# A step order from a finer model of the engines, and queries and keys kept in the tile of the scores

## The diff under test

Three things change; `STREAMS` stays 4.

1. The durations in `steps_of` are replaced (most by a few per cent; "MX" 0.45 to 0.242, "O" 1.1 to 0.873, "S" 1.15 to 0.97 and 2.1 to 1.9).
2. `schedule()` models more: time between an engine's step and what another sees of it, the cost of changing between the whole and a split PE array, a halved TensorE clock after idle windows, DVE steps that wait while GpSimd runs, the pair of rotary product buffers, and how far ahead of ScalarE the scores may run. It chooses per engine and then takes the earliest start; ties go by a rank with `AGE` 10 for 30, a bias by kind of step and one by sequence, and a number of free banks kept by kind of step in place of `SPARE`.
3. The tiles `qT` and `kT` are gone. Queries, keys, the loaded rows and the small blocks' tiles lie in `E` (the scores' tile) and `VV`. No instruction is added or taken away.

```diff
-PE, DVE, ACTE, POOL = "TensorE", "VectorE", "ScalarE", "GpSimd"
-REACH = {PE: 0.25, DVE: 0.13, ACTE: 0.2, POOL: 0.1}
-TABLE_LOAD = 1.3
-REFILL = 0.1
-AGE = 30.0
-SPARE = 2
-OWN = ("PV", "PJ", "D", "O0", "O1")
-def vec(n):
-    return n / 960 + 0.065
+PE, DVE, ACTE, POOL = ENGINES = "TensorE", "VectorE", "ScalarE", "GpSimd"
+TAIL = {PE: 0.16, DVE: 0.08, ACTE: 0.13, POOL: 0.04}
+SIGHT = {PE: 0.06, DVE: 0.04, ACTE: 0.04, POOL: 0.085}
+OWN_RESULT = 0.03
+REACH = {PE: 0.22, DVE: 0.12, ACTE: 0.17, POOL: 0.12}
+TABLE_LOAD = 1.45
+PORT_SWITCH = 0.04
+FIRST_STEP = 21.0
+WINDOW, PHASE, IDLE_BELOW, BUSY_FROM, HALVED = 3.413, 1.0, 0.4, 0.8, 1.95
+ENTER_TILED = {"row32": 0.094, "row64": 0.094, "col32": 0.12, "col64": 0.1}
+LEAVE_TILED = {"row32": 0.1, "row64": 0.1, "col32": 0.114, "col64": 0.151}
+AGE = 10.0
+TURN = [0, 2, 0, 0, 0, 1, 0, 0, 1, 0, -5, 0, 0, 7, -6, 0]
+AHEAD = {"flat": 4.3, "small": 2.9}
+FAVOUR = {
+    (POOL, "prob", "small"): 112, (POOL, "xb", "flat"): 72, (ACTE, "O", "flat"): 56, (ACTE, "exp", "rope"): -32,
+    (ACTE, "exp", "small"): -44, (PE, "C", "small"): 8, (PE, "D", "ff"): 6, (PE, "HC", "small"): -2,
+    (PE, "PJ", "flat"): -4, (PE, "PT", "small"): 10, (PE, "RS", "small"): 2, (PE, "S", "small"): 20,
+    (PE, "T", "ff"): -6, (PE, "T", "flat"): -94, (PE, "V", "small"): 4, (PE, "VAR", "small"): 2,
+    (DVE, "C", "small"): -48, (DVE, "HC", "small"): 2, (DVE, "VAR", "small"): 2, (DVE, "keys", "small"): 2,
+    (DVE, "max", "rope"): -4, (DVE, "max", "small"): -20, (DVE, "norm", "small"): 138}
+KEEP = {
+    (PE, "C", "small"): 2, (PE, "G", "small"): 1, (PE, "K", "flat"): 1, (PE, "K", "rope"): 2,
+    (PE, "K", "small"): 1, (PE, "MX", "small"): 2, (PE, "O", "flat"): 1, (PE, "PJ", "flat"): 2,
+    (PE, "PJ", "rope"): 1, (PE, "PT", "flat"): 2, (PE, "PT", "rope"): 2, (PE, "PT", "small"): 3,
+    (PE, "Q", "rope"): 2, (PE, "Q", "small"): 2, (PE, "RS", "small"): 3, (PE, "S", "flat"): 2,
+    (PE, "S", "rope"): 2, (PE, "S", "small"): 2, (PE, "T", "ff"): 2, (PE, "T", "small"): 1, (PE, "U0", "ff"): 1,
+    (PE, "V", "flat"): 3, (PE, "V", "rope"): 2, (PE, "V", "small"): 2, (PE, "VAR", "small"): 2}
...
-        add(PE, "S0", 1.15, *ready, fills=("S0", "S1", "S2", "S3"))
+        add(DVE, "V", 0.6, (PE, "V"), empties="V")
+        add(PE, "S0", 0.97, *ready, fills=("S0", "S1", "S2", "S3"))
...
+def tiling_of(key):
+    engine, step, b, _ = key
+    if step[0] == "S":
+        return "row64" if KIND[b] == "flat" else "row32"
+    return "col32" if step[:2] == "MX" else "col64" if step[0] == "O" else "whole"
+def switch(old, new):
+    if old == new:
+        return 0.05 if old == "col64" else 0
+    return LEAVE_TILED.get(old, 0) or ENTER_TILED.get(new, 0)
+def waits_for_port(key):
+    return key[0] == DVE and key[1] in ("norm", "squares", "factors", "heads")
+def kind_of(key):
+    engine, step, b, _ = key
+    return engine, step if step in ("U0", "U1") else step.rstrip("0123"), KIND[b]
+class Clock:
+    def __init__(self):
+        self.busy, self.halved = [0.0] * 4000, [True]
+    def is_halved(self, w):
+        while len(self.halved) <= w:
+            share = self.busy[len(self.halved) - 1] / WINDOW
+            self.halved.append(share < (BUSY_FROM if self.halved[-1] else IDLE_BELOW))
+        return self.halved[w]
+    def run(self, t, work):
+        while work > 1e-12:
+            w = int((t + PHASE) / WINDOW)
+            speed = 1 / HALVED if self.is_halved(w) else 1
+            until = (w + 1) * WINDOW - PHASE
+            can = (until - t) * speed
+            if can >= work:
+                self.busy[w] += work / speed
+                t += work / speed
+                work = 0
+            else:
+                self.busy[w] += until - t
+                work -= can
+                t = until + 1e-9
+        return t
...
-    order = {e: [] for e in (PE, DVE, ACTE, POOL)}
-    free = {e: 0.0 for e in order}
+    index = {key: i for i, key in enumerate(cost)}
+    rank = {key: way[key] - AGE * key[3] + FAVOUR.get(kind_of(key), 0) + TURN[key[3]] for key in cost}
+    keep = {key: KEEP.get(kind_of(key), 0) for key in cost}
+    tiling = {key: tiling_of(key) for key in cost}
+    table_for = {key: table_of(key) for key in cost}
+    port = {key: waits_for_port(key) for key in cost}
+    ahead = {key: AHEAD.get(KIND[key[2]]) if key[0] == PE and key[1][0] == "S" else None for key in cost}
+    turning = {key: KIND[key[2]] == "rope" and key[0] == DVE and key[1] in ("Q0", "Q1", "K0", "K1") for key in cost}
+    order = {e: [] for e in ENGINES}
+    free = {e: FIRST_STEP for e in ENGINES}
     vacant = {i: 0.0 for i in range(BANKS)}
-    end, bank_of, table = {}, {}, "exp"
+    end, bank_of, table, array = {}, {}, "exp", "whole"
+    pool_from = pool_to = 0.0
+    turned, added = 0, []
+    clock = Clock()
     left = {key: len(after[key]) for key in cost}
-    ready = [key for key in cost if not left[key]]
+    ready = {e: [] for e in ENGINES}
     known = {}
-    while ready:
-        best = None
-        for key in ready:
-            e = key[0]
-            if key not in known:
-                known[key] = max([end[a] + (REACH[a[0]] if a[0] != e else 0.0 if e == PE else 0.1)
-                                  for a in after[key]], default=0.0)
-            start, banks = max(free[e], known[key]), []
-            if fills[key]:
-                n = len(fills[key])
-                open_ = [i for i in vacant if vacant[i] is not None]
-                if len(open_) < n or fills[key][0] not in OWN and len(open_) - n < SPARE:
-                    continue
-                banks = sorted(open_, key=lambda i: (vacant[i], i))[:n]
-                start = max(start, vacant[banks[-1]])
-            score = (start, AGE * key[3] - way[key], key)
-            if best is None or score < best[0]:
-                best = (score, key, start, banks)
-        _, key, start, banks = best
-        e, _, b, s = key
-        switch = table_of(key) not in (None, table)
-        table = table_of(key) or table
-        if e == PE and start > free[e] + 0.02:
-            start += REFILL
-        end[key] = free[e] = start + cost[key] + (TABLE_LOAD if switch else 0)
+    def make_ready(key):
+        e = key[0]
+        known[key] = max([end[a] + (SIGHT[e] if a[0] != e else OWN_RESULT if e != PE else -1e9)
+                          for a in after[key]] + [0.0])
+        ready[e].append(key)
+    for key in cost:
+        if not left[key]:
+            make_ready(key)
+    while len(end) < len(cost):
+        choice = None
+        open_ = sorted([i for i in vacant if vacant[i] is not None], key=lambda i: (vacant[i], i))
+        for e in ENGINES:
+            best = None
+            for key in ready[e]:
+                t, n = known[key], len(fills[key])
+                if n:
+                    if len(open_) - n < keep[key]:
+                        continue
+                    if vacant[open_[n - 1]] > 0:
+                        t = max(t, vacant[open_[n - 1]] + SIGHT[PE])
+                if turning[key] and turned >= 2:
+                    if turned - 2 >= len(added):
+                        continue
+                    t = max(t, added[turned - 2] + SIGHT[DVE])
+                if ahead[key] is not None:
+                    t = max(t, free[ACTE] - ahead[key])
+                able = free[e]
+                if e == PE:
+                    able += switch(array, tiling[key])
+                elif e == ACTE and table_for[key] not in (None, table):
+                    able += TABLE_LOAD
+                start = max(able, t)
+                if port[key] and pool_from <= start < pool_to:
+                    start = pool_to + PORT_SWITCH
+                score = (start, -rank[key], index[key])
+                if best is None or score < best[0]:
+                    best = (score, key, start, open_[:n])
+            if best is not None and (choice is None or best[2] < choice[2]):
+                choice = best
+        _, key, start, banks = choice
+        e = key[0]
+        ready[e].remove(key)
+        free[e] = clock.run(start, cost[key]) if e == PE else start + cost[key]
+        end[key] = free[e] + TAIL[e]
         order[e].append(key)
-        ready.remove(key)
+        array = tiling[key] if e == PE else array
+        table = table_for[key] or table
+        if e == POOL:
+            pool_from, pool_to = start, free[e]
+            if key[1] in ("RQ0", "RQ1", "RK0", "RK1"):
+                added.append(end[key])
+        turned += turning[key]
         for unit, i in zip(fills[key], banks):
-            bank_of[b, s, unit] = i
+            bank_of[key[2], key[3], unit] = i
             vacant[i] = None
         if empties[key]:
-            vacant[bank_of[b, s, empties[key]]] = end[key] + REACH[e]
+            vacant[bank_of[key[2], key[3], empties[key]]] = end[key]
         for user in users.get(key, []):
             left[user] -= 1
             if not left[user]:
-                ready.append(user)
```

(139 more changed lines are left out.)

29 lines of the change are left out of this document (11 added, 18 removed).

## What the kernel has to compute

```python
x = L0(x, ...)   # 16 heads of 64 with rotary positions, self and cross; gelu feed-forward
x = L1(x, ...)   # 16 heads of 8, self and cross; gelu (tanh) feed-forward
x = L2(x, ...)   # 16 heads of 64, self and cross; gated gelu feed-forward
x = L3(x, ...)   # 16 heads of 8, keys and queries normalised per head; gated silu feed-forward

# in each attention block, after an adaptive layer norm h of x:
sim = jnp.einsum('bhid,bhjd->bhij', q, k) * scale
attn = jax.nn.softmax(sim, axis=-1)
x = x + jnp.einsum('bhij,bhjd->bhid', attn, v) @ W_out + b_out
```

## Where the time went without the edit

| | |
|---|---|
| time, median of 3 runs | 1689.47 us (1688.17 to 1692.95) |
| profiled execution | 1690.91 us, span 1688.9 us |
| TensorE (PE) busy | 1518.5 us, 90% |
| VectorE (DVE) busy | 1403.1 us, 83% |
| ScalarE (ACT) busy | 1095.0 us, 65% |
| GpSimd (POOL) busy | 911.7 us, 54% |
| mean granted TensorE clock | 0.97 |

### Its profile

One profiled execution on the slowest core, in us unless ns is written; L12 is line 12 of the kernel. 1 busy time (PEld: TensorE's weight loads), 2 busy tenths in 40 slices (PEclk: granted clock), 3 DMA queues, 4 the chain that ended last, 5 costly groups with the idle time before them and its releaser, 6 DMA issues.

```text
span 1688.9 us, 40850 instructions
## 1 busy us (share of the span) xinstructions
PE 1518.5 (90%) x15228; PEld 1196.7 (71%) x15228; DVE 1403.1 (83%) x3745; ACT 1095.0 (65%) x4765; POOL 911.7 (54%) x1028
## 2 busy tenths in 40 slices
PE   6988999999889989999988989999989999989875
PEld 5876777677667777777766767776767778767653
DVE  5878788988997778898898868998898888888864
ACT  1766778657565777756576667766666686775632
POOL 3746454555765546455566646545575664554432
PEclk9999999999999999999999999999999999999975
DMA  9100000000000000000000000000000000000000
GB/s 328 37 1 2 2 2 2 7 4 4 7 8 2 2 1 2 2 7 7 6 3 7 2 2 2 2 7 1 7 7 7 2 2 2 2 2 3 3 1 3
DMA packets 14437, 20.91 MB, mean 12 GB/s; under 512 B 4064, under 2 KB 10784, under 8 KB 14240
## 3 DMA queue, kind: packets, MB, share of 16 engines
q1 hardware_dynamic: 14240, 18.31, 3.3%
HBM read 17.25 MB, written 1.05 MB: 11 GB/s over the span
## 4 chain that ended last, share of the span: by engine, by line
PE 47%; DVE 38%; POOL 8%; ACT 5%; issue 2%; DMA 0%; SPq 0%; POOLq 0%; ACTq 0%; DVEq 0%
DVE negmax L1007 9%; PE ps L665 9%; PE ps L691 6%; PE ps L552 6%; PE ps L704 5%; POOL E L859 5%; DVE E L1108 4%; ACT E L752 4%; DVE xn L967 3%; PE ps L678 3%; DVE E L1060 3%; PE ps L629 3%; PE ps L643 2%; PE ps L576 2%; PE ps L567 2%; PE ps L655 2%
## 5 line engine op out<-in xcount | busy, mean ns | idle before, releaser
L752 ACT ACTIVATE E<-ps,negmax 128x128 f32<-128x128 f32 x2048 | 719.3, 410 | 261.9 <-DVE negmax L1007 249.4
L859 POOL TENSOR_TENSOR E<-E,rinv 128x512 f32<-128x512 f32 x512 | 525.2, 1042 | 375.3 <-DVE rinv L1016 373.2
L752 ACT ACTIVATION_READ_ACCUMULATOR E<-ps,negmax 128x1 f32 x2048 | 509.7, 250 | 0.0
L1007 DVE TENSOR_REDUCE negmax<-ps 128x4 f32<-128x512 f32 x512 | 330.1, 680 | 59.3 <-PE ps L629 33.8
L665 PE MATMUL ps<-consts,E 128*128 128x128 f32 x2048 | 316.8, 285 | 39.7 <-POOL E L859 24.1
L1108 DVE COPY E<-ps 128x512 f32<-128x512 f32 x448 | 299.8, 678 | 54.6 <-PE ps L665 52.4
L665 PEld LDWEIGHTS ps<-consts,E 128*128 128x128 f32 x2048 | 233.0, 144 | 116.0 <-POOL E L859 67.6
L852 POOL TENSOR_TENSOR E<-E,prod 128x512 f32<-128x512 f32 x128 | 162.3, 1274 | 73.9 <-DVE prod L1063 72.2
L807 POOL TENSOR_TENSOR rstd<-ve,consts 128x1 f32<-128x1 f32 (+1 forms) x192 | 107.9, 563 | 83.5 <-DVE ve L960 74.0
L691 PE MATMUL ps<-E,VV 128*64 128x128 f32 x2048 | 139.4, 282 | 2.2 <-DVE E L1108 2.1
L761 ACT ACTIVATE VV<-ps 128x512 f32<-128x512 f32 x128 | 77.3, 671 | 89.8 <-PE ps L567 89.5
(11 more groups left out here) (130 smaller groups left out, 2757.1 us busy)
## 6 DMA issues: line engine op xcount, KB each, us to landing
w_f<-res_f SPq DMA_DIRECT2D x6, 256.0 KB, 11.5
qT<-in_x SPq DMA_DIRECT2D x16, 64.0 KB, 1.8
w_wq<-res_wq SPq DMA_DIRECT2D x2, 512.0 KB, 7.8
w_wk<-res_wk SPq DMA_DIRECT2D x2, 512.0 KB, 8.4
w_wv<-res_wv SPq DMA_DIRECT2D x2, 512.0 KB, 9.1
w_wo<-res_wo SPq DMA_DIRECT2D x2, 512.0 KB, 9.8
w_cq<-res_cq SPq DMA_DIRECT2D x2, 512.0 KB, 10.8
w_co<-res_co SPq DMA_DIRECT2D x2, 512.0 KB, 13.7
```

Of the source, the lines that this page charges most:

```text
L752: last = nc.scalar.activation(E[p][:, h, :], bank(u, j * N, (j + 1) * N), ACT.Exp, bias=negmax[p][:, h:h + 1], accum_out=sums[p][:, h:h + 1])
L859: tt(e, e, rinv[p][:, T4 * g:T4 * g + T4].unsqueeze(2).broadcast_to([N, T4, N]), ALU.mult).then_inc(done[POOL], 1)
L1007: nc.vector.tensor_reduce(negmax[p][:, T4 * g:T4 * g + T4], bank(u).rearrange("p (h m) -> p h m", h=T4), AX, ALU.max, negate=True).then_in ...
```

## Timing with the edit

The edit saved 4.4% of the run time.

The kernel takes 1616.24 us (median of 4 runs, 1611.97 to 1619.61), against 1689.18 us before (4 runs). The ratio is 0.9563, with a 95% interval of 0.9533 to 0.9593: 73 us faster. The profiled execution took 1611.97 us, with a span of 1610.2 us.

The account below looks back on a forecast made before the run. TensorE and VectorE were taken to bound the kernel together (94% and 89% busy between 200 and 400 us). 1689 less 20 for the tail and 35 for the middle's idle time gave 1634; predicted 1635 us, range 1585 to 1695.

Parts of the forecast that it names:

- The end gets shorter: Last 89 us, only the last sequences left: four in flight end closer together, 15 us, plus 5 for fewer low-clock matmuls.
- 15 and 5: Tail of the kernel: 15 us from sequences ending closer together, 5 us from fewer matmuls at the low clock.
- TensorE's and VectorE's busy times stay almost as they are: Whole kernel: arithmetic is untouched, so busy times of 1518.5 and 1403.1 us stay almost as they are.
- A quarter of the middle's 126 us of idle time goes: Middle, TensorE idle: closer durations, banks kept per step kind and fewer form changes take 35 us, an estimate.
- Moving queries and keys into the scores' tile adds no work and no wait: Queries and keys moving into E: no added work and no added wait found.
- The way to the other side: Between start and tail: sequences run alike blocks, 1576 us lengthen by 3%, 47 us; kernel 1716 us; slower 0.12.

## Review

### Why the prediction was right, and where its sum was not

The change made the kernel 73 us faster, 1689.2 to 1616.2 us. The prediction said 1635 us, in a range that holds 1616. In the profiled executions the span fell by 78.7 us. That parts into 50.9 us less TensorE busy time once the half clock, the stretches with a granted clock of 0.50, is taken out (1479.9 to 1429.0), 5.5 us less loss at the half clock and 22.4 us less idle time.

**The main cause** is a step order in which TensorE changes the form of its array (whole, or split into groups of rows or columns) 654 times for 891, found without making it wait more (148 us of idle time for 170). A pair of a transpose step and a split-array product took 0.94 us where its parts without a change would take 0.65: 0.14 to 0.15 us for one change, so 34 us for 237. Switching off the planner's charge for these changes brought the count to 846, TensorE's busy time from 1462 back to 1513 us, and the kernel to 1676.9 us. These changes are somewhat under half of the 78.7 us, though; the rest is less waiting, seen as idle time or hidden in the busy time, and less half clock. Putting the charge alone into the old planner brought the count to 557, took 46 us off the corrected busy time, and made the kernel slower, 1752.4 us, since idle time rose by 74 us and the half clock cost 39 us more. (The old durations already hold part of a change, so that planner counted part of it twice; a charge counted once was not run.) What is special in the new order is that it has both.

**That it has both comes in part from the planner's rules and in part from one chosen order.** Without the two biases, but with the finer durations, the array, the clock and the kept banks, the kernel took 1695.4 us, more than before. Without the small bias by sequence alone, 1 to 7 us on seven of sixteen sequences, it took 1673.5 us. Each of four kernels that take one number or term out of the new planner lost 57 to 106 us. A term's own worth can't be read from that, as every removal also swaps a picked order for an unpicked one. The time that the planner itself expects parts the two. It gives 1561 us for the kernel after, and 1582 to 1640, median 1610, for 200 random settings of the small bias by sequence: about 50 us come from the setting alone, against a measured 57. Across such settings, the 10 us per later sequence in place of 30 are worth 33 us and the bias by kind of step 41 us in the median, by this model and not by runs. That the numbers were found by trying many of them is not on record, but none of the 200 comes within 20 us of them, so a setting taken blindly is an unlikely source.

Point by point:

- *The end gets shorter as the later sequences are held back by 10 us instead of 30: 20 us.* Right in size and in cause. The last 416 matmuls took 89.1 us before and 68.5 us after, 13 us of it idle time and 8 us busy (15 and 5 were forecast). The last four sequences open their last block within 55 us of one another, for 152 us before; with 30 put back it is 161 us, and the last 416 matmuls take 91.5 us. In two other kernels with 10 they took 68 us. (With the array charge off it was 80 us, so it isn't the only thing that moves it.)
- *TensorE's and VectorE's busy times stay almost as they are.* This step failed. They fell by 56.3 and 34.5 us, and TensorE's is the larger part of the gain. The instructions were the same, but busy time holds what order brings in: the array's changes, the half clock, and for VectorE the length of its norm.
- *A quarter of the middle's 126 us of idle time goes, 35 us.* Mis-sized. It fell by 10 us, and the wait for GpSimd's division, which was named for it, stayed (24.3 us for 24.1). Fewer form changes were counted in as part of these 35 us of idle time; they are in busy time instead, and larger. The middle's 59 us is 49 busy and 10 idle. That the predicted time came within 19 us is partly luck: the idle term was 25 us too large, and that hid half of the 49 us of busy time that were left out.
- *Moving queries and keys into the scores' tile adds no work and no wait.* Right: with the old order and the new places the kernel took 1690.3 us, 1.0006 of before.
- *The way to the other side: with 10 us all four sequences run the same kind of block, 1716 us.* Its first half came true and its second did not. By the order in which TensorE opens the blocks, at least three of the four sequences are in the same kind of block (wide attention, small attention or feed-forward) 46% of the middle's time after, for 22% before; yet TensorE's idle time in the middle fell. The new planner without its biases has such meetings 54% of the time and takes 1695.4 us with 202 us of idle TensorE; with 30 put back it has them 30% of the time and takes 1722.6. So meeting blocks alone don't set the time.

**What stays open.** Of the 50.9 us of corrected busy time, the 237 changes explain about 34, at 0.145 us each. Going by the kernels near 560 to 600 changes (1424 to 1434 us) and near 850 to 890 (1468 to 1480 us), the slope of the corrected busy time is 0.15 us for a change too, and the new order lies some 12 us below that line at 654. Most of the remaining 17 us is waiting that the trace counts as busy, because matmuls' ends are modelled and outlast short waits. Setting each time from one matmul's start to the next against the usual one for such a pair, at the full clock, gives 10 to 12 us less of such hidden waiting after than before. That is an estimate from the two traces; 5 to 7 us stay unexplained. What the finer durations, the modelled clock and the kept banks bring, each by itself, was not run.

The VectorE part is clear in the traces. Of 176 norms, 86 started while GpSimd was running an instruction before the change, and took 676 ns in the mean; the other 90 took 337 ns. Of the 86, 24 took no longer than the others; 61 of the remaining 62 ended 81 to 89 ns after GpSimd's instruction had ended, so they waited for it. After the change only 34 started so, and 15 of them waited. The order avoids them, and VectorE's norm fell from 88.5 to 64.4 us in all. How much of that reached the end was not isolated.

### What to carry to other kernels

Where engines are near 90% busy, ask what is inside the busy time before counting idle time: here a change of the array's form cost 0.14 to 0.15 us that no wait shows. Group the split-array steps, but only together with an order that keeps TensorE fed: in this kernel, grouping added alone to the old planner made it 3.8% slower. An order picked for one exact set of numbers is brittle, so an experiment on one rule of a planner has to be compared with other orders of the same planner, not only with the picked one. Where the planner's own expected time follows the chip, as here, it can price many of them before any is run.

### What was not expected of the hardware

- A single change of the array's form costs 0.14 to 0.15 us of TensorE, with all its inputs ready: 0.94 us against 0.65 for a pair of steps, and 0.137 us per change between two kernels whose counts are 891 and 557.
- VectorE's norm, 128x128 from SBUF to SBUF with two scalars per partition, takes 337 ns, and 676 ns in the mean (up to 1.3 us) when it starts while GpSimd runs: 61 of the 62 lengthened ones of the kernel before ended 81 to 89 ns after GpSimd's instruction. The wait lies inside VectorE's busy time in the trace. Norms that started in the last 50 to 240 ns of GpSimd's instruction, or beside one of 128x1 or 128x16, mostly took the usual time.
- The half clock costs more in the less well filled orders: TensorE was busy 69 us at it in the kernel after, 80 us before, and 143 to 162 us in the three slowest kernels, whose idle time is 202 to 245 us.
